# A graph network on one core: relu and iota in PSUM, one-hots as comparisons, the inverse degree as a scale of ScalarE's relus

**Profile.** How to read it: one execution, slowest core, us unless ns; L and a number is a source line. 1 busy time by engine, 2 the same in 40 slices (tenths; PEclk the granted TensorE clock), 3 DMA queues, 4 the chain that set the end, 5 groups by cost and what they waited for, 6 DMA issues and landing times.

```text
span 3023.6 us, 70042 instructions
## 1 busy us (share of the span) xinstructions
PE 2847.1 (94%) x18353; PEld 2300.6 (76%) x18353; DVE 2224.7 (74%) x5843; ACT 1720.1 (57%) x3463; POOL 1884.4 (62%) x1901
## 2 busy tenths in 40 slices
PE   5859999999999979999999989999999899999998
PEld 5656777777777748888888878888888677777776
DVE  5238878888888846766666656666666699999998
ACT  2437877878788753444444434444444366666666
POOL 1057645555555107777777667777777677777774
PEclk9979999999999999999999999999999999999999
DMA  8975655555555327878888778878788678877876
GB/s 261 374 232 156 177 157 162 166 161 165 162 162 168 108 75 228 236 230 227 232 230 229 207 211 232 230 228 230 229 228 228 184 219 218 218 218 218 218 217 166
DMA packets 552629, 619.56 MB, mean 205 GB/s; under 512 B 70803, under 2 KB 445129, under 8 KB 552371
## 3 DMA queue, kind: packets, MB, share of 16 engines
q1 hardware_dynamic: 438808, 467.67, 51.7%
q0 software_dynamic: 61936, 124.72, 17.0%
q10 hardware_dynamic: 51744, 25.70, 2.9%
HBM read 411.58 MB, written 206.21 MB: 204 GB/s over the span
## 4 chain that ended last, share of the span: by engine, by line
PE 37%; POOL 34%; issue 16%; DMA 6%; ACT 4%; DVE 1%; POOLq 1%; SPq 1%; ACTq 0%; DVEq 0%
POOL rows_b L1383 33%; DMA hs_table<-hs_out 4%; PE bank L984 3%; PE bank L1003 3%; PE bank L995 3%; PE bank L1486 3%; PE bank L1009 3%; PE bank L1013 3%; PE bank L989 3%; PE bank L985 3%; PE bank L1494 3%; PE bank L1478 2%; PE bank L1501 2%; PE bank L1502 2%; PE bank L1510 2%
## 5 line engine op out<-in xcount | busy, mean ns | idle before, releaser
L1383 POOL DMA_INDIRECT rows_b<-y_table,idx_b x1416 | 1405.2, 992 | 593.4 <-issue 404.5
L966 POOL DMA_INDIRECT frows_b<-hs_table,fidx_b x472 | 469.7, 995 | 473.9 <-DVE fpre_b L1161 228.7
L1605 DVE TENSOR_TENSOR pre_b<-bank,rows_b 128x512 f32<-128x512 f32 x354 | 244.1, 690 | 291.8 <-issue 184.1
L1478 PE MATMUL bank<-psi_dst_s,xt_b 128*128 128x128 f32 x2832 | 381.8, 279 | 30.3 <-DMA xt_b<-xT 16.2
L1486 PE MATMUL bank<-z_b,to_slot 128*128 128x128 f32 x2832 | 388.8, 281 | 21.9 <-DVE pre_b L1605 20.2
L1543 ACT COPY agg_b<-bank 128x424 f32<-128x424 f32 x354 | 182.4, 515 | 393.8 <-PE bank L1494 391.6
L1599 DVE TENSOR_SCALAR to_node<-iota_row,dloc_c,invdeg_c 128x128 f32<-128x128 f32 x1416 | 397.3, 361 | 0.0
L1551 ACT ACTIVATE m_b<-pre_b 128x512 f32<-128x512 f32 x354 | 222.2, 628 | 272.9 <-DVE pre_b L1605 271.5
L1494 PE MATMUL bank<-to_node,m_b 128*128 128x128 f32 x2832 | 374.4, 275 | 2.1 <-ACT m_b L1551 2.1
L1478 PEld LDWEIGHTS bank<-psi_dst_s,xt_b 128*128 128x128 f32 x2832 | 351.1, 195 | 33.0 <-issue 27.5
L1486 PEld LDWEIGHTS bank<-z_b,to_slot 128*128 128x128 f32 x2832 | 346.8, 193 | 35.9 <-issue 23.3
(11 more groups left out here) (157 smaller groups left out, 4647.1 us busy)
## 6 DMA issues: line engine op xcount, KB each, us to landing
dl_b<-dloc_d SPq DMA_DIRECT2D x354, 256.0 KB
xt_b<-xT SPq DMA_DIRECT2D x354, 212.0 KB
xT<-xnew_b SPq DMA_DIRECT2D x236, 212.0 KB
y_table<-yrow_b SPq DMA_DIRECT2D x236, 192.0 KB
fdl_b<-dloc_d SPq DMA_DIRECT2D x118, 256.0 KB
xt_in<-in_xT SPq DMA_DIRECT2D x98, 256.0 KB, 4.8
hs_table<-hs_out ACTq DMA_DIRECT2D x98, 256.0 KB, 6.8
fx_b<-in_xT SPq DMA_DIRECT2D x118, 212.0 KB, 3.1
```

Of the source, the lines that this page charges most:

```text
L966: nc.gpsimd.indirect_dma_start(frows_b[:, i.slot(AHEAD), k, :], None, hs_table, bass.IndirectOffsetOnAxis(ap=fidx_b[:, i.slot(AHEAD), k:k ...
L1383: nc.gpsimd.indirect_dma_start(rows_b[:, i.slot(UNROLL), k, :], None, table, bass.IndirectOffsetOnAxis(ap=idx_b[:, i.slot(UNROLL), k:k + 1 ...
L1478: last = nc.tensor.matmul(wide[0][:, b * D:(b + 1) * D], xt_b[:, i.slot(UNROLL), FROM[b]:FROM[b] + WIN], psi_dst_s[:, l, :], start=True, s ...
L1605: v.tensor_tensor(pre_b[:, j.slot(2), :], wide[1][:, 0:K * D], rows_b[:, j.slot(UNROLL), :, :].rearrange("p k d -> p (k d)"), ALU.add).the ...
```

**Timings so far.**

- time, median of 3 runs: 3026.9 us (3024.21 to 3031.26)
- the profiled execution's own time: 3025.45 us
- its span: 3023.6 us
- busy share: TensorE, weight loads: 94%, 76%
- VectorE, ScalarE, GpSimd: 74%, 57%, 62%
- chain that ended last: TensorE 37%, GpSimd 34%, issue 16%, DMA 6%, ScalarE 4%
- granted TensorE clock, mean: 0.982

**Reference program.**

```python
deg = segment_sum(ones(E), dst)
inv_deg = (1.0 / maximum(deg, 1.0))[:, None]
for l in range(3):
    m = relu(concatenate([x[dst], x[src]], -1) @ psi_w[l] + psi_b[l])
    agg = segment_sum(m, dst) * inv_deg
    x = relu(concatenate([x, agg], -1) @ phi_w[l] + phi_b[l]) + x
return x @ dp_w + dp_b
...
x = _layernorm(x1 + layers(x1))      # x1: the output of the first layer norm
```

**Change tried.** The iota row and the iota column are copied once into PSUM bank 7, which the last layer had used as its second bank for transposed rows; that one is now bank 3, and the projection keeps bank 2 alone. `to_slot` compares `dl_b` with the iota column in PSUM, broadcast, by a tensor_tensor. `to_node` is one tensor_tensor for the four blocks, where there were four tensor_scalars, and holds plain ones. The inverse degree is the scale of four relus on ScalarE, where there was one over the four blocks. The second relu is written in place, into PSUM bank 1, and VectorE adds xt_b to it from there.

```diff
+        ends = [bank[3], bank[6]]
+        row_p, col_p = bank[7][:, 0:WIN], bank[7][:, WIN:WIN + 1]
...
-            nc.vector.tensor_scalar(to_slot[:, i.slot(2), :], dl_b[:, i.slot(3), :], iota_col[:, 0:1], None,
+            nc.vector.tensor_tensor(to_slot[:, i.slot(2), :], dl_b[:, i.slot(3), :], col_p.broadcast_to([WIN, BS]),
                                     ALU.is_equal).then_inc(made, 1)
...
-                    wait(pe, g_relu, q.n(base))
+                    wait(pe, g_xnew, q.n(base))
...
-                        wait(pe, f_sum, y.n(-1))
+                        wait(pe, f_sum, y.n())
...
-                    nc.tensor.matmul(bank[2 + y.slot(2)][:, 0:BN], dp_s[:], xnew_b[:, y.slot(UNROLL), :], start=True, stop=True).then_inc(g_y, 1)
+                    nc.tensor.matmul(bank[2][:, 0:BN], dp_s[:], xnew_b[:, y.slot(UNROLL), :], start=True, stop=True).then_inc(g_y, 1)
...
-                    wait(act, g_xnew, q.n(base))
-                    nc.scalar.activation(relu_b[:], bank[1][:, 0:BN], ACT.Relu, bias=phi_b_col[:, l:l + 1]).then_inc(g_relu, 1)
+                    nc.scalar.activation(bank[1][:, 0:BN], bank[1][:, 0:BN], ACT.Relu, bias=phi_b_col[:, l:l + 1]).then_inc(g_relu, 1)
...
-                    nc.scalar.activation(m_b[:, j.slot(2), :], pre_b[:, j.slot(2), :], ACT.Relu).then_inc(g_m, 1)
+                    for b in range(K):
+                        last = nc.scalar.activation(m_b[:, j.slot(2), b * D:(b + 1) * D], pre_b[:, j.slot(2), b * D:(b + 1) * D], ACT.Relu,
+                                                    scale=invdeg_c[:, bass.ds(j.n(0, K) + b, 1)])
+                    last.then_inc(g_m, 1)
...
+            if l == 0:
+                v.tensor_copy(row_p, iota_row[:]).then_inc(iota_kept, 1)
+                v.tensor_copy(col_p, iota_col[:]).then_inc(iota_kept, 1)
+                dve.wait_ge(iota_kept, 2)
...
-                    for b in range(K):
-                        last = v.tensor_scalar(to_node[:, j.slot(2), b, :], iota_row[:], dloc_c[:, bass.ds(j.n(0, K) + b, 1)],
-                                               invdeg_c[:, bass.ds(j.n(0, K) + b, 1)], ALU.is_equal, ALU.mult)
-                    last.then_inc(g_node1h, 1)
+                    v.tensor_tensor(to_node[:, j.slot(2), :, :], row_p.unsqueeze(1).broadcast_to([SLOTS, K, WIN]),
+                                    dloc_c[:, bass.ds(j.n(0, K), K)].unsqueeze(2).broadcast_to([SLOTS, K, WIN]),
+                                    ALU.is_equal).then_inc(g_node1h, 1)
...
-                    v.tensor_tensor(xnew_b[:, q.slot(UNROLL), :], relu_b[:], xt_b[:, q.slot(UNROLL), :], ALU.add).then_inc(g_xnew, 1)
+                    v.tensor_tensor(xnew_b[:, q.slot(UNROLL), :], bank[1][:, 0:BN], xt_b[:, q.slot(UNROLL), :], ALU.add).then_inc(g_xnew, 1)
```

More of the change, by code:

```diff
@@ L202, in gnn_kernel @@
         iota_made = sem("iota_made")
+        iota_kept = sem("iota_kept")
         const_made = sem("const_made")
@@ L1414, in gnn_kernel @@
         agg_b = sb("agg_b", [D, 2, BN])
-        relu_b = sb("relu_b", [D, BN])
         xnew_b = sb("xnew_b", [D, UNROLL, BN])
@@ L1521, in body @@
                     for c in range(CT):
-                        last = nc.tensor.transpose(bank[6 + t.slot(2)][0:CP, c * D:(c + 1) * D], fsum[:, t.slot(2), c * CP:(c + 1) * CP], ident[:])
+                        last = nc.tensor.transpose(ends[t.slot(2)][0:CP, c * D:(c + 1) * D], fsum[:, t.slot(2), c * CP:(c + 1) * CP], ident[:])
                     last.then_inc(f_rows, 1)
@@ L1536, in body @@
                     for c in range(CT):
-                        last = nc.scalar.activation(yrow_b[:, g.slot(UNROLL), c, :], bank[6 + g.slot(2)][0:CP, c * D:(c + 1) * D], ACT.Identity,
+                        last = nc.scalar.activation(yrow_b[:, g.slot(UNROLL), c, :], ends[g.slot(2)][0:CP, c * D:(c + 1) * D], ACT.Identity,
                                                     bias=fshift[:, g.slot(2), c:c + 1], scale=frstd[:, g.slot(2), c:c + 1])
@@ L1582, in body @@
                     wait(dve, f_rows, t.n(-1))
-                    v.scalar_tensor_tensor(fsum[:, t.slot(2), :], bank[2 + t.slot(2)][:, 0:BN], norm_c[:, 3:4], x1_b[:, t.slot(3), :],
+                    v.scalar_tensor_tensor(fsum[:, t.slot(2), :], bank[2][:, 0:BN], norm_c[:, 3:4], x1_b[:, t.slot(3), :],
                                            ALU.add, ALU.add).then_inc(f_sum, 1)
@@ L1592, in body @@
                     for c in range(CT):
-                        last = v.bn_stats(fstats[:, c, :], bank[6 + f.slot(2)][0:CP, c * D:(c + 1) * D])
+                        last = v.bn_stats(fstats[:, c, :], ends[f.slot(2)][0:CP, c * D:(c + 1) * D])
                     last.then_inc(f_st, 1)
```

**After the run.** Run time went up by 1.1%.

| | before | after |
|---|---|---|
| time, median (4 runs each) | 3025.56 us | 3058.69 us (3055.14 to 3059.9) |
| ratio, 95% interval | | 1.0109 [1.0096, 1.0122] |
| span of the profiled execution | 3023.6 us | 3053.3 us |
| first two layers together | 1234.2 us | 1211.8 us |
| last layer, to the end | 660.9 us | 716.2 us |

The kernel became slower by 1.1%, 33 us, where 75 us were forecast. The layers' times are read from the two traces: a layer is counted from VectorE's first copy of its indices (at 1128.46, 1744.45 and 2362.66 us before; at 1125.33, 1731.35 and 2337.08 us after). The last layer lost 55 us, and the first two gained 22 us. Another 3 us were gained ahead of the layers, where the change does nothing, so the two profiles lie 30 us apart.

A forecast was written before the change was run, and what follows sets the result against it. It took the last layer as bound by a VectorE-ScalarE circle, the first two by TensorE; +0.87 (relus), -0.41 (to_node), +0.21 (to_slot) gave +0.67 us a batch, +79 us over 118 batches, less a few: 3102 us, between 3070 and 3122.

The forecast's parts named there:

- The main cause: Last layer, 118 batches: the longer relus pass straight into the period, 5.31 to about 5.98 us, +79 us; slower 0.93.
- the circle: Last layer, VectorE and ScalarE: pre_b, relu, two deviation steps, fshift and VectorE's list to the next pre_b, 5.31 us a batch.
- The relus: ScalarE, last layer: four scaled relus at 1.50 us against 0.63 us for one, +0.87 us a batch.
- The sizes of the comparisons: VectorE, last layer: both one-hots at 0.69 us; to_node -0.41 us, to_slot +0.21 us a batch.
- the term for the first two layers: First two layers: ScalarE can take the longer relus, VectorE's 0.20 us saved buy nothing; a few us less allowed.
- one stretch of 50 us: First two layers: TensorE busy for 50.00 of 50 us, gathers 37.81, VectorE 35.27, ScalarE 21.20 us.
- The idea that the gathers might run undisturbed more often: First two layers, GpSimd: a few us less allowed, should the gathers run undisturbed more often.

**Why the prediction was wrong.**

The forecast was 3102 us, between 3070 and 3122 us; 3058.7 us were measured. Two terms of its sum were off, 24 us in the last layer and 22 us in the first two; with either of them right the forecast would have come to about 3080 us, inside the range.

**The main cause was right.** The kernel is slower because the four scaled relus lengthen a circle between ScalarE and VectorE in the last layer: two small steps for the rows' deviation stand behind the relus in ScalarE's program, and all of VectorE's next batch waits for them. With one unscaled relu put back (and the inverse degree left out) the kernel took 2984.5 us instead of 3058.7, and with the four relus kept and only the two steps moved ahead of them 2987.2 us. So of the relus' 74 us about 3, which is within the spread of the runs, belong to the work itself; the rest is the place where it stands.

One part of it held only in one direction. The prediction called the circle the period of the kernel before, so that whatever the relu gains or loses passes straight into it. But the circle, 5.31 us a batch, was one of three limits close together: the chain of waits (what released what, followed back in the trace) ran through TensorE's products, which take 5.19 us a batch where they alone hold the layer (the run with one relu), and four gathers took 5.37 us, with a mean of 1043 ns and 0.30 us between them. With to_node 0.24 us shorter and nothing else changed, the last layer became 4 us shorter and not 28. For a longer relu this makes no difference, since the circle is then the longest of the three.

**The relus were priced too high.** The prediction took 1.50 us for four scaled relus from the four scaled activations of the output rows; they took 1.28 us, and started 0.11 us later behind pre_b than the one relu had. That is +0.76 us for a forecast +0.87. In the trace one such relu, with a scale column, takes 390 ns, and the output's activation, with a scale and a bias column, 456 ns. The Trainium skill, "ScalarE: Activation LUTs", section "What ACT_TABLE_LOAD costs", says that each operand given as a column adds about 93 ns; the trace has the same direction with 66 ns between the two, which also differ in their input (SBUF and 128 partitions for the relu, PSUM and 106 for the output). The sizes of the comparisons were right: to_slot +0.20 us and to_node -0.43 us, for a forecast +0.21 and -0.41. The period came to 5.83 us where 5.98 were forecast, and the last layer lost 55 us and not 79.

**The step that failed was the term for the first two layers, put at a few us.** The prediction took one stretch of 50 us in which TensorE was busy throughout, and concluded that VectorE's savings buy nothing there, but for a few us. The layers gained 22 us. Most stretches before had gaps in TensorE (48.27 of 50 us busy from 1400 to 1450), the chain of waits of the first layer was 73% gathers on GpSimd and 25% the gaps between them, and the gathers' mean was 971 ns with an undisturbed 944. After the change they are undisturbed; TensorE then holds the chain in the first layer, and the gathers still hold it in the second (73%). The idea that the gathers might run undisturbed more often was there, but not its size: 27 ns on each of 944 gathers are 25 us, as long as the gathers are the chain.

The other kernels' traces bear this out. The first column is the gathers' mean in the first two layers, the second what it comes to above 944 ns over 944 gathers, the third by how much these layers are longer than the 1211.8 us of the kernel after:

| kernel | mean, ns | above 944 ns, us | layers longer by, us |
|---|---|---|---|
| before | 971 | 25 | 22 |
| before, to_node without the factor | 964 | 19 | 17 |
| before, with that and four scaled relus | 952 | 8 | 7 |
| after, iotas in SBUF | 950 | 6 | 6 |
| after, second relu in SBUF | 948 | 4 | 5 |
| after, one unscaled relu | 945 | 1 | 0 |

**What disturbed the gathers** is VectorE's work from SBUF operands: a gather that started under a comparison of two SBUF operands took 1.40 us instead of 0.94, and ended 0.82 us after the comparison; under an addition of two SBUF operands (xnew_b before the change) one took 1.32 us and ended 0.82 us after the addition. After the change, with a PSUM operand in each of these instructions, none of 1416 took more than 957 ns. The Trainium skill, "GPSIMD Engine Reference", section "Specifications", says that GpSimd shares its interfaces to SBUF with VectorE, with contention for VectorE instructions that have two SBUF inputs or run in a two-port mode; the trace agrees for the first kind. The old to_slot, which compared one SBUF tensor with one SBUF column, stretched gathers too (42 of the 91 that started under it in the first two layers); whether it ran in such a mode no run shows. What the placement is worth depends on the rest. Without the relus in the way, PSUM operands and the comparisons as single instructions took the kernel from 3017.0 us (the kernel before with the factor left out of to_node) to 2984.5 us: by the two profiles 17 us in the first two layers and 13 us in the last one, where without them the gathers held the chain with 79%. Beside the relus, the iotas back in SBUF gave 3064.8 us and the second relu back in SBUF 3059.1 us, not measurably more than 3058.7.

The medians thus add up as follows:

| step | us | change |
|---|---|---|
| before (13 runs, the last comparison) | 3029.2 | |
| to_node without the factor | 3017.0 | -12 |
| and the operands in PSUM, one instruction per one-hot | 2984.5 | -32 |
| and four scaled relus: the change as a whole | 3058.7 | +74 |

The sum is 30 us and not 33, because the kernel before took 3025.6 us in the runs beside the change. The order of the steps matters: put on the kernel before alone, with the shorter to_node, the four relus gave 3067.4 us, 50 us above 3017.0 and not 74, since there the gathers already hold the last layer's period up, and since the first two layers became 10 us shorter with them.

**What stays open:** why four relus shift the work of the kernel before so that its first two layers become 10 us shorter. The gathers' mean fell from 964 to 952 ns, and the traces show which meetings went away: of the gathers above 960 ns, 56 started under to_slot and 32 under xnew_b with the one relu, and 12 and 12 with the four. Why the later end of the relus moves these two was not isolated.

**What to carry to other kernels.**

When an engine's instruction gets longer, look at what stands behind it in the same program, not only at who reads its result: two steps of 0.28 and 0.20 us moved ahead of the relus turned a loss of 33 us (3058.7 against 3025.6) into a gain of 42 us (2987.2 against 3029.2, the kernel before in the runs beside it). And read a chain of waits over the whole of a stage before calling one engine its bound; one stretch of 50 us without gaps showed TensorE as the bound of a layer that the gathers held, and the change of VectorE's work was worth 22 us there, though VectorE had time to spare, because it took a disturbance away from the gathers.

**What was not expected of the hardware.**

A gather's issue on GpSimd is stretched from 0.94 to 1.40 us by a VectorE comparison with two SBUF operands that starts 0.09 us ahead of it; it ends 0.82 us after the comparison, as if it had waited for its end. With one of the two operands in PSUM the mean over the first two layers is 944 ns, and no gather takes more than 957. The comparison itself takes the same time from either place: 678 ns for to_node with the iota in PSUM, 679 ns with it in SBUF. And four VectorE comparisons of 128x128 took 0.86 us without the multiplication by a second column, against 1.10 us with it.
